# Cross-attention and routed feed-forward: VectorE's statistics of the x tile, moved from behind the attended tile's copy to in front of it

### What is the reference?

```python
# x (4,1024,256), context (4,77,192), 16 heads of 16; all float32
def _L0_xattn_ref(x, context, context_mask, Wq, Wk, Wv, Wo):
    q = (x @ Wq).reshape(B, N, HEADS, hd).transpose(0, 2, 1, 3)
    k = (context @ Wk).reshape(B, M, HEADS, hd).transpose(0, 2, 1, 3)
    v = (context @ Wv).reshape(B, M, HEADS, hd).transpose(0, 2, 1, 3)
    scores = jnp.einsum('bhid,bhjd->bhij', q, k) * scale
    scores = jnp.where(context_mask[:, None, None, :], scores, max_neg)
    attn = jax.nn.softmax(scores, axis=-1)
    out = jnp.einsum('bhij,bhjd->bhid', attn, v)
    return out.transpose(0, 2, 1, 3).reshape(B, N, DIM) @ Wo

def _L0_ffn_ref(x, ...):          # H=256, DFF=1024, one shared and 7 routed experts, top 2
    out = _swiglu(flat, shared_gate, shared_up, shared_down)
    probs = jax.nn.softmax(flat @ router_w.T, axis=-1)
    ...
    for e in range(E_ROUTED):
        routed = routed + combine[:, e:e + 1] * _swiglu(flat, routed_gate[e], routed_up[e], routed_down[e])
    return (out + routed).reshape(orig_shape)

x = x + _L0_xattn_ref(_layernorm(x), ctx_768, mask_BxS2_bf1, Wq, Wk, Wv, Wo)
x = x + _L0_ffn_ref(_layernorm(x), ...)
```

### Which lines change?

In VectorE's part of a step, the statistics of x tile i+3 (`bn_stats`, `bn_aggr`, 128x256 float32) are issued directly behind the maximum of tile i+1. Before, they were issued behind the copy of the transposed attended tile (`attT`). Nothing else is changed; their waits move with them.

```diff
                 if has(1):
                     maximum(tile(1) + 1)
+                if has(3):
+                    n = tile(3) + 1
+                    dv.wait_ge(ld_xa[(s + 3) % UNROLL], uses(tile(3), (s + 3) % UNROLL, UNROLL) * 16)
+                    if has(1):
+                        dv.wait_ge(ac_xn, tile(1) + 1)
+                    norm_stats(xa[:, (s + 3) % UNROLL, :], stat1[:, (s + 1) % 2, :], mv1[:, (s + 1) % 2, :], dv_bn1, dv_ag1, n)
                 if has(-2):
                     dv.wait_ge(pe_ot, tile(-2) + 1)
...
                     V.tensor_copy(attT[:].rearrange("p k n -> p (k n)"), ps[:, banks(tile(0))[0], 0:D]).then_inc(dv_ont, 1)
-                if has(3):
-                    n = tile(3) + 1
-                    dv.wait_ge(ld_xa[(s + 3) % UNROLL], uses(tile(3), (s + 3) % UNROLL, UNROLL) * 16)
-                    if has(1):
-                        dv.wait_ge(ac_xn, tile(1) + 1)
-                    norm_stats(xa[:, (s + 3) % UNROLL, :], stat1[:, (s + 1) % 2, :], mv1[:, (s + 1) % 2, :], dv_bn1, dv_ag1, n)
                 if has(-1):
                     heads = ps[:, G0, :].rearrange("p (h c) -> p h c", h=H)
```

### Where does the old version spend its time?

One profiled execution on the slowest core, in us unless ns is written; L12 is line 12 of the kernel. 1 busy time (PEld: TensorE's weight loads), 2 busy tenths in 40 slices (PEclk: granted clock), 3 DMA queues, 4 the chain that ended last, 5 costly groups with the idle time before them and its releaser, 6 DMA issues.

```text
span 1200.3 us, 29985 instructions
## 1 busy us (share of the span) xinstructions
PE 1146.8 (96%) x11602; PEld 1106.7 (92%) x11603; DVE 581.1 (48%) x1285; ACT 455.1 (38%) x810; POOL 361.0 (30%) x473
## 2 busy tenths in 40 slices
PE   5999999989999999999999999999999999999995
PEld 3788788779999999999999999999999999999995
DVE  5576667647443333354336354543445346433342
ACT  1567666644223223342224343423243224223221
POOL 1244444320577000013322323223223223223222
PEclk8999999999999999999999999999999999999998
DMA  5133333341523110114213332412114211112111
GB/s 206 50 99 103 95 103 95 103 172 54 148 38 53 53 49 30 52 36 140 35 22 80 93 107 52 125 33 35 25 27 136 26 31 31 28 29 35 22 31 18
DMA packets 66730, 81.00 MB, mean 67 GB/s; under 512 B 18137, under 2 KB 60633, under 8 KB 65625
## 3 DMA queue, kind: packets, MB, share of 16 engines
q1 hardware_dynamic: 48976, 41.13, 12.0%
q0 software_dynamic: 16160, 19.22, 10.1%
q10 hardware_dynamic: 1528, 19.75, 4.2%
HBM read 53.26 MB, written 27.03 MB: 67 GB/s over the span
## 4 chain that ended last, share of the span: by engine, by line
PE 86%; DVE 6%; issue 3%; DMA 2%; ACT 1%; POOL 0%; POOLq 0%; ACTq 0%; DVEq 0%
PE ps L688 48%; PE ps L674 24%; PE ps L535 2%; PE ps L519 2%; PE ps L511 2%; PE ps L554 2%; DVE stat L947 2%; PE ps L660 1%; DVE att L995 1%; DVE qT L1006 1%; PE ps L526 1%; PE ps L542 1%; DMA out_rows<-arena,rows_s 1%; DVE mv L950 1%; DMA routes<-in_ctx_w 1%
## 5 line engine op out<-in xcount | busy, mean ns | idle before, releaser
L688 PE MATMUL ps<-xT_hi,w_hi 128*128 128x256 f32 x1664 | 472.1, 284 | 2.1 <-DVE arena L1042 2.1
L688 PE MATMUL ps<-xT_hi,w_lo 128*128 128x256 f32 x1664 | 471.6, 283 | 0.0
L688 PE MATMUL ps<-xT_lo,w_hi 128*128 128x256 f32 x1664 | 471.6, 283 | 0.0
L805 ACT ACTIVATE arena<-ps 128x512 f32<-128x512 f32 x208 | 124.1, 597 | 537.3 <-PE ps L688 537.2
L688 PEld LDWEIGHTS ps<-xT_hi,w_hi 128*128 128x128 f32 x1664 | 320.2, 192 | 2.4 <-issue 2.2
L688 PEld LDWEIGHTS ps<-xT_lo,w_hi 128*128 128x128 f32 x1664 | 320.2, 192 | 0.1
L688 PEld LDWEIGHTS ps<-xT_hi,w_lo 128*128 128x128 f32 x1664 | 320.1, 192 | 0.0
L1042 DVE TENSOR_TENSOR arena<-arena,ps 128x512 f32<-128x512 f32 x208 | 142.8, 687 | 332.0 <-PE ps L688 328.4
L452 POOL DMA_INDIRECT out_rows<-arena,rows_s x74 | 121.3, 1639 | 432.2 <-DVE rows_s L1065 386.8
L674 PE MATMUL ps<-w_hi,hid_hi 128*128 128x256 f32 x832 | 240.5, 289 | 0.2 <-issue 0.2
L674 PE MATMUL ps<-w_lo,hid_hi 128*128 128x256 f32 x832 | 237.3, 285 | 0.0
(11 more groups left out here) (145 smaller groups left out, 1079.0 us busy)
## 6 DMA issues: line engine op xcount, KB each, us to landing
raw<-in_experts ACTq DMA_DIRECT2D x6, 3072.0 KB, 10.8
arena<-in_x SPq DMA_DIRECT2D x64, 128.0 KB, 3.3
raw<-in_experts SPq DMA_DIRECT2D x2, 3072.0 KB, 10.1
x_d<-x SPq DMA_DIRECT2D x32, 128.0 KB, 3.7
xn_d<-xn SPq DMA_DIRECT2D x32, 128.0 KB, 2.8
xT_d<-both_T SPq DMA_DIRECT2D x32, 128.0 KB, 2.1
arena<-xT_d SPq DMA_DIRECT2D x16, 256.0 KB
arena<-x_d SPq DMA_DIRECT2D x16, 256.0 KB, 2.9
```

What stands on the lines that cost most here:

```text
L688: i = mm(ps[:, bank, cut(f * BLK, BLK)], w[par][:, cut(o, P)], a[:, k, :], start=k == 0 and n == 0, stop=k == KT - 1 and n == 2)
L805: nc.scalar.activation(gate[:, p % 2, :], ps[:, GATE + p % 2, :], ACT.Silu).then_inc(b_silu[p], 1)
```

### How long did it take before?

| | before |
|---|---|
| median of 3 runs | 1200.32 us (1198.01 to 1205.62) |
| profiled execution, its own time / its span | 1202.05 us / 1200.3 us |
| TensorE (PE) busy, whole span | 1146.8 us, 96% |
| VectorE (DVE) busy, whole span | 581.1 us, 48% |
| from 100 to 140 us: PE, DVE, ACT, POOL busy | 37.64, 27.71, 26.35, 17.89 of 40 us |
| granted TensorE clock in that stretch | 1.00 |
| PE's weight load of L511 waiting for DVE's qT copy (L1006), 60 to 225 us | 19.3 us in 25 waits |
| ACT's xn2 or xn (L739) waiting for POOL (L409), 60 to 225 us | 52.8 us in 50 waits |
| starts of L511's first matmul in the chain that ended last | 122.15, 128.68, 135.21, 142.37, 149.10 us |

### What happened to the run time?

Change in run time: -0.52%.

The changed kernel takes 1194.79 us (median of 10 runs, 1194.1 to 1196.91), the kernel before beside it 1200.58 us (10 runs). The ratio is 0.9948, 95% interval 0.9936 to 0.9961: 5.8 us or 0.5% less. The prediction had 1190.8 us with a range of 1185.5 to 1197.5; the time lies in it, and the gain is 5.8 us where 9.5 were forecast. The profiled execution spans 1193.1 us (before 1200.3).

The account below looks back on a forecast made before the run. Attention steps were taken as bound by VectorE's serial row up to qT, then by x1 behind the output projection. A gain of 0.34 us a step over 28 steps, 9.5 us, gave 1190.8 us, range 1185.5 to 1197.5.

Parts of the forecast that it names:

- The gap was there: VectorE ahead of the attT copy: 0.87 us idle takes the 0.67 us statistics of x, some 0.2 us to spare.
- qT earlier by 0.43 us: VectorE's reciprocal no longer waits for the statistics; qT comes about 0.43 us earlier, up to 0.67 us in routing steps.
- The sum x1 takes back the rest: TensorE's transposed scores wait for x1 behind the output projection, limiting the gain to 0.24 us, 0.44 us in routing steps.
- The failed step: From projection's end to transposed scores: two semaphores of 0.06 us each, sum 0.42, weight load 0.13; start at about 129.07.
- The number of steps: Attention stage: 28 steps at 0.34 us each, from rounds of four gaining 1.36 us, make 9.5 us.
- The way to slower: Statistics wait before attT, costing about 0.3 us a step more than saved: near 1209 us; slower by over 1% 0.05.

### Why was the prediction right in its mechanism and too large in its size?

**Main cause, shown.** Before the change VectorE did a serial row: copy of the transposed attended tile, statistics of the x tile, reciprocal, attended values, statistics of the residual sum x1, copy of the next query tile qT. TensorE stood for the last of these at the end of each step. The statistics of the x tile (0.67 us from their start to the next operation's) left this row. They now run in time in which VectorE waits for TensorE's transposes. The place alone makes the gain: with two further bn_stats of 0.72 us in all put in the new place the kernel took 1194.55 us, as fast as the changed one (1194.79 us), and with the same two put in the old place it took 1200.53 us, as slow as the kernel before (1200.58 us), with its step lengths of 7.16, 6.74 and 6.53 us.

**The gap was there: right.** The prediction had the copy of the attended tile keep its start with some 0.2 us to spare. It did, and 0.41 us of idle time is left in front of the copy in an ordinary step. The other 0.2 us came with the shorter step: the scores and their maximum now run further ahead of the transposed scores, and the copy starts 1.25 us after the start of the maximum's last operation (129.13 - 127.88) instead of 1.05 us (125.95 - 124.90).

**qT earlier by 0.43 us: right, but not all of it could be used.** The reciprocal starts 0.13 us after the query matmuls instead of 0.58, and the qT copy 1.43 us after them instead of 1.85, 0.42 us earlier. The scores start 0.35 us earlier against them (1.95 instead of 2.30 us), because they now queue behind the projection's matmuls. With qT put in front of the statistics of x1, its copy was done 0.34 us before the scores' weight load, and the scores came no sooner (1.96 us).

**The sum x1 takes back the rest: right.** The prediction said that the transposed scores would wait for x1, which waits for the output projection, and so set the step. Without the projection's PSUM bank in the sum and without TensorE's wait for it the ordinary step took 6.19 us instead of 6.40; with qT first, so that the sum started 0.16 us later, it took 6.55. In the kernel's code TensorE waits because the projection's result lies in columns of the bank that the transposed scores write next. The Trainium skill, PSUM — Partial Sum Buffer, section "PSUM bank collisions raise a hardware error", has PSUM guarded by semaphores per bank and quadrant, not by address; no run here lets the two meet, and what the runs show is the price of the wait, 0.21 us a step.

**The failed step: the hand-overs and the weight load in that loop.** From the projection's end to the first matmul of the transposed scores the prediction added 0.06 us for a hand-over, 0.42 for the sum, 0.06 for a second hand-over and 0.13 for the weight load, 0.67 us. Two places of the kernel before show a gap of 0.06 us: from the end of the scores to the maximum (129.49 to 129.55) and from qT to the scores' weight load; neither is one of these two. In the changed kernel the sum starts 131.73 - 131.59 = 0.14 us after the end that the profile models for the projection, and the weight load 132.27 - 132.15 = 0.12 us after the sum's end; the matmul follows it by 0.03 us. These terms add up to 0.71 us, only 0.04 more than forecast, but the short last one gave nothing back, as the distance that hardly changed is the one from the weight load, not the one from that first matmul. From the weight load to the next query matmuls it is 3.70 us (129.57 - 125.87), in the kernel before 3.73 (132.91 - 129.18), while from the first matmul it is 3.67 us against 3.60. So the two hand-overs cost 0.14 us a step more than forecast, 0.03 us came back, and the net 0.11 us is what an ordinary step missed: 0.13 us gained instead of 0.24. In the two steps with routing work it was 0.32 to 0.34 instead of 0.44. (By the prediction's own terms the transposed scores of a routing step start at 142.57 and not at 142.56 us, which changes nothing.)

**The number of steps, and the whole.** A round of four gained 26.95 - 26.03 = 0.92 us, not 1.36. The prediction counted 28 steps; the traces show 25 steps, from 54.74 to 223.24 us before and from 53.87 to 216.50 us after, that together gained 5.9 us; the ones ahead of them hardly changed, and the last one is 0.15 us longer. Measured were 5.8 us between the medians and 7.2 us between the profiled spans, of which 0.9 us came ahead of these steps.

**The way to slower did not happen.** The prediction's strongest way to slower was that the statistics meet a wait of their own in the new place and hold up the copy of the attended tile. The copy starts 0.44 us ahead of the query matmuls, in the kernel before 0.43 us.

**GpSimd and ScalarE, a rival that the prediction did not name.** In the kernel before, ScalarE waited for GpSimd in both normalisations of a step, 52.8 us in 50 waits from 60 to 225 us. After the change one of the two waits is gone (41.1 us in 26), and the exponentials wait 0.45 us for TensorE instead. That relief is not the gain: with the extra statistics in the old place the normalisation of the x tile was as early (0.96 us after the query matmuls, before 2.25), and the time was the old one.

### What carries over to other kernels?

Work of an in-order engine that nobody waits for soon belongs in front of an operation which itself waits for another engine. Here 0.67 us of it cost nothing there. With 0.72 us more it still cost nothing, though the copy behind it came 0.16 us later, because the next operation had a wait of its own.

What such a move gives is not the length of the work but the distance to the next loop. So work out that loop (here projection, sum, transposed scores) term by term before naming a gain, with each hand-over measured at the same pair of engines and for the same shape: 0.06 to 0.08 us a step was lost to each of two that were taken as 0.06 us. Count such a loop from weight load to weight load where the weight load is what waits.

A name in a list of waits is a guess once two releasers come close together: with qT ready earlier the scores came no sooner, though qT was named, and the wait that did bind was called "issue".

### What did the runs show of the hardware?

A hand-over from one engine to another had no fixed length here: from VectorE's end to TensorE's weight load it was 0.06 us for qT in the kernel before (128.62 to 128.68, 128.62 being 128.23 + 0.39) and 0.12 us for the sum x1 in the changed one, 0.12 us again with qT put first (133.63 to 133.75, with 133.63 = 133.21 + 0.42). From the modelled end of TensorE's matmuls to VectorE's start it was 0.07 us behind the scores (154 columns, 125.93 to 126.00) and 0.14 us behind the projection (256 columns, 131.59 to 131.73); whether the second is the hand-over or the model of the matmul's end stays open.

The weight load of the transposed scores lost its lead when it had to wait: it stood 0.03 us ahead of its matmul instead of 0.12 to 0.13 us, in the steps with x1's wait (132.27 to 132.30) against those without it (129.18 to 129.31 in the kernel before, 129.52 to 129.64 where the sum left the projection out).
